# Order of scatters and gathers in GpSimd's list of the first experts

**Profile.** The page is one execution under the profiler, slowest core; times in us unless marked ns, Lnnn a source line. Parts: engine busy times, 40 slices in busy tenths (PEclk is TensorE's granted clock), DMA queues, the critical chain, the costliest instruction groups (busy, mean ns, idle before and its releaser), DMA issues. The chain is left out here.

```text
span 1029.0 us, 30690 instructions
## 1 busy us (share of the span) xinstructions
PE 793.5 (77%) x9969; PEld 587.7 (57%) x9969; DVE 738.2 (72%) x2232; ACT 496.9 (48%) x1719; POOL 551.6 (54%) x950
## 2 busy tenths in 40 slices
PE   1999998999954888449999999999971149888780
PEld 1777777777731565327767667667650126665560
DVE  2789999999968333237888888888878784765434
ACT  1777777777730122027676676676750005233320
POOL 2576444444322477366676676676610065777772
PEclk9999999999976799769999999999995559999985
DMA  5122211111122143034243333332210022565758
GB/s 145 56 80 70 74 70 68 68 68 68 66 73 66 48 127 108 4 95 132 100 132 96 124 125 96 125 122 97 93 59 3 19 70 64 162 191 156 209 147 241
DMA packets 98743, 100.83 MB, mean 98 GB/s; under 512 B 24510, under 2 KB 76076, under 8 KB 98658
## 3 DMA queue, kind: packets, MB, share of 16 engines
q1 hardware_dynamic: 92002, 90.09, 28.3%
q0 software_dynamic: 6656, 9.66, 3.4%
HBM read 60.84 MB, written 44.17 MB: 102 GB/s over the span
## 5 line engine op out<-in xcount | busy, mean ns | idle before, releaser
L543 ACT ACTIVATE P<-bank,mx 128x120 f32<-128x120 f32 x1024 | 276.5, 425 | 43.7 <-DVE mx L780 43.6
L448 PE MATMUL bank<-ident,P 128*120 128x128 f32 x1024 | 165.3, 284 | 32.7 <-ACT P L543 31.2
L780 DVE TENSOR_REDUCE mx<-bank 128x4 f32<-128x480 f32 x256 | 149.7, 647 | 6.6 <-PE bank L435 4.3
L448 PEld LDWEIGHTS bank<-ident,P 128*120 128x120 f32 x1024 | 106.8, 137 | 77.2 <-ACT P L543 42.9
L607 POOL TENSOR_SCALAR rs<-mv 128x1 f32<-128x1 f32 x128 | 28.7, 224 | 173.4 <-DVE mv L762 173.3
L464 PE MATMUL bank<-PT,Vb 120*32 120x128 f32 x2048 | 105.9, 279 | 0.0
L1554 POOL DMA_INDIRECT xg<-token_rows,tokens x64 | 65.3, 1020 | 71.5 <-DVE tokens L1608 49.8
L464 PE MATMUL bank<-PT,headcols 120*32 120x128 f32 x2048 | 102.9, 273 | 0.0
L634 POOL TENSOR_TENSOR Qm<-qf,qmask 128x512 f32<-128x512 f32 x64 | 66.7, 1042 | 65.8 <-ACT qf L527 64.2
L425 PE MATMUL bank<-bp,identb 128*128 128x480 bf16 x384 | 99.7, 371 | 1.2 <-POOL bp L626 1.2
L1564 POOL DMA_INDIRECT expert_sums<-y,sum_rows x64 | 73.1, 1142 | 26.4 <-issue 18.6
(11 more groups left out here) (239 smaller groups left out, 1797.5 us busy)
## 6 DMA issues: line engine op xcount, KB each, us to landing
expert_sums<-zeros SPq DMA_DIRECT2D x32, 512.0 KB, 3.5
choice_rows<-zeros SPq DMA_DIRECT2D x32, 384.0 KB, 2.4
yrows<-choice_rows SPq DMA_DIRECT2D x32, 384.0 KB, 3.1
XT<-expert_sums SPq DMA_DIRECT2D x16, 512.0 KB, 7.0
XS<-expert_sums SPq DMA_DIRECT2D x16, 512.0 KB, 6.4
w<-in_w13T SPq DMA_DIRECT2D x8, 704.0 KB, 4.2
token_rows<-payload SPq DMA_DIRECT2D x32, 128.0 KB, 1.7
ctx<-in_ctxT SPq DMA_DIRECT2D x64, 60.0 KB, 1.9
```

What stands on the lines that cost most here:

```text
L448: mm = nc.tensor.transpose(TB[r % 2][0:KV, S * j:S * j + S], t.P[:, r, j, :], t.ident[:])
L543: e = nc.scalar.activation(t.P[:, r, j, :], heads(SC[r])[:, j, :], ACT.Exp, bias=t.mx[:, G * r + j:G * r + j + 1], scale=-1.0)
L780: ve.tensor_reduce(t.mx[:, G * r:G * r + G], heads(SC[r]), AX.X, ALU.min).then_inc(ev.mins, 1)
```

**Timings so far.**

| | before |
|---|---|
| median of 3 runs | 1030.63 us |
| the profiled execution | 1030.82 us |
| its span | 1029.0 us |
| PE busy | 793.5 us (77%) |
| DVE busy | 738.2 us (72%) |
| POOL busy | 551.6 us (54%) |
| ACT busy | 496.9 us (48%) |
| mean granted clock | 0.906 of full speed |

**Computes.**

```python
scores = softmax(xf @ gate_w.T)                       # xf: 4096 tokens x 128
_, idx = top_k(scores + gate_b, 6)
weights = take_along_axis(scores, idx, axis=1)
flat_e = idx.reshape(-1)
order = argsort(flat_e)
se = flat_e[order]
pos = arange(T * 6) - starts[se]
tok = order // 6
xb = zeros((64, 64, 128)).at[se, pos].set(xf[tok], mode='drop')
h = silu(einsum('ecd,eid->eci', xb, w1)) * einsum('ecd,eid->eci', xb, w3)
yb = einsum('eci,edi->ecd', h, w2)
valid = (pos < 64)
contrib = yb[se, minimum(pos, 63)]
y = zeros_like(xf).at[tok].add(contrib * (weights.reshape(-1)[order] * valid)[:, None])
z = silu(xf @ ws1.T) * (xf @ ws3.T) @ ws2.T           # shared expert
x = x + tanh(g_ffn[0]) * (y + z)
```

**Patch.** In GpSimd's loop over the groups, the call that issues the four scatters of group g now stands ahead of the call that issues the four gathers of group g + 2.

```diff
             fetch(0)
             fetch(1)
             for g in range(NG):
+                place(g)
                 if g + 2 < NG:
                     fetch(g + 2)
-                place(g)
             for u in range(2):
                 pool.wait_ge(placed[u], 64 * (NG // 2))
```

**Effect.** The edit hardly moved the run time (+0.26%).

The changed kernel takes 1033.53 us (median of 33 runs), the kernel before 1030.81 us in the same comparison (33 runs). The ratio is 1.0026, with a 95% interval of 1.0017 to 1.0036: the change costs 2.7 us, between 1.8 and 3.7 us. The profiled execution took 1033.83 us, its span 1032.1 us. Single executions of each kernel spread over 6 to 7 us, so differences between two traces are read stage by stage and not from the spans.

What follows compares the result with a forecast made beforehand. TensorE's sequence of one group after another was taken to set the stage's time; delays of 3 x 1.3 = 3.9 us plus 0.5 us in the last group gave 1030.6 + 4.4 = 1035.0 us, between 1031.8 and 1039.5.

Steps and rivals of the forecast that it cites:

- the slack of over 10 us: Between each group's gathers and TensorE's transposes: over 10 us to spare before the change, lost when gathers go one group later.
- The first term that was mis-sized: the time from landing to transposes: Third group: 0.6 us semaphore plus 0.4 us first weight load after the gather's landing; transposes at 367.8 us, 1.3 us late.
- The second: how often the delay comes: In the run of eight groups: 1.3 us at every second group, three times, 3.9 us, passed on through GpSimd's scatters.
- the way to a much slower time: Weight loads released by TensorE slip later, stretching last gathers' landing by another 1 us or more per group; about 1038 us.
- The third: the last group: Last group's gathers: a shorter turn from transposes to scatters, but no weight load beside them; only 0.5 us added.

Runs made afterwards that it cites:

- the single pause: The kernel before, with only the last group's gathers behind the scatters of the group two earlier, two fills between: ratio 1.0008 (1032.33 us against 1031.45 us).

**Why the time rose by 2.7 us, and where the forecast of 4.4 us was off.**

The main cause: in the new order the gathers of a group go out one group later, and the last of the four lands just when TensorE wants to transpose its rows. GpSimd comes to its issue only 9.2 us after the start of the scatters ahead of it (361.99 - 352.83 in the third group), the weight loads of the next group are in flight beside it, and it takes 3.9 to 4.8 us to land in place of 2.1 to 2.8 us. TensorE then waits for it in the fourth to seventh group, 0.27 + 0.41 + 0.49 + 0.25 = 1.42 us. This is shown from both sides. With the weight loads held back until the gathers had landed, and GpSimd's order as changed, the last gather of a four landed in 2.8 us or less where the trace has it, the period of the groups went back to 10.88 us and the kernel took 1.0004 times the time before (0.9992 to 1.0016, where the changed kernel has 1.0017 to 1.0036). With two of the four gathers put ahead of the scatters again, the landings stayed at up to 4.4 us but had 2.4 us to spare, and the time was 1.0002 times that before. With the gathers one more group late it was 91 us more, in one execution.

**What was forecast rightly.** That TensorE's sequence of groups sets the stage's time; that no work is added or removed; that the slack of over 10 us (9.0 us in the last group) turns into a race with the last gather; that nothing gets earlier, since the first scatters wait for their outputs (VectorE's scaling releases them at 352.83 us, after 15.75 us of idle time); and that the weight loads are what makes the landing slow. The time forecast was 1035.0 us, and 1033.53 us lies in its range of 1031.8 to 1039.5 us. The total is nearer than its parts: the stage lost 1.67 us in the trace where the forecast had 4.4 us, and the rest of the measured 2.7 us, 1 us, comes from something the forecast did not have. That the total came out so near is in part luck.

**The first term that was mis-sized: the time from landing to transposes.** The forecast added 0.6 us for the semaphore and 0.4 us for the first weight load to the landing, and so had the third group 1.3 us late. The trace shows 0.1 us or less: the last gather issued at 394.89 us landed 4.8 us later, at 399.7 us, and the transposes began at 399.78 us. The other 0.3 us came from a landing of 4.3 us; the third group's last gather, issued at 361.99 us, took 3.9 us and came at 365.9 us, just before its transposes were due (365.97 us). It cost nothing.

**The second: how often the delay comes.** The forecast had three delays of 1.3 us, at every second group, 3.9 us, handed on by GpSimd's scatters to the gathers of two groups on, with a landing fixed at 4.3 us. The trace has four small ones, one behind the other, and another path hands them on: the weight loads. TensorE releases both loads of a group, of 704 and of 352 KB. After the transposes at 388.41 us the second one started at 395.29 us, 6.9 us later, its last packet ended at 398.94 us, the last gather of the sixth group landed at 399.7 us, and its transposes began at 399.78 us. View of windows of the changed kernel, while the 352 KB move and right behind them (stretch, its length, PE, PEld, DVE, ACT and POOL busy us with counts, granted clock, DMA share, GB/s):

```profile
396.20:398.90 2.70, 2.70 (x18) 1.85 (x17) 0.75 (x1) 0.00 (x0) 1.59 (x2) 1.00 0.63 164
399.00:399.70 0.70, 0.46 (x2) 0.00 (x0) 0.00 (x0) 0.20 (x1) 0.40 (x2) 1.00 0.03 12
```

In the third to the seventh group of the changed kernel, and in the five fours of gathers beside loads in the kernel before, the last gather landed 0.6 to 0.9 us after the last packet of the 352 KB load. So a group that starts late makes the loads late, these the last gather, and that the next group. The landing grew with it, from 3.9 us in the third group to 4.8 us in the sixth. That the last gather ends with the second load and not the first is read from the packets; the experiments held both back or left both out. The forecast named this drift as the way to a much slower time, 1 us or more per group; it is there, with under 1 us in all.

**The third: the last group.** 0.5 us was added for its gathers. They took 2.1 us, with no weight load beside them, and its transposes waited for nothing (9.17 against 9.16 us). What came here was another loss, 0.34 us: the granted clock fell from 2.4 to 1.2 GHz under the last output matmuls. In the kernel before it stood at 2.4 GHz from 344.9 to 426.8 us, and these matmuls were done at 425.7 us. In the changed kernel it stood there from 344.2 to 426.1 us. The delayed matmuls began at 425.51 us, after TensorE had waited 1.40 us for VectorE, the clock fell in their midst, and they took 1.43 in place of 1.09 us.

**What stays open.** The stage accounts for 1.67 us in the one trace of each kernel (1.33 us up to the last transposes, since the first period was 0.10 us shorter, and 0.34 us behind them); the measured 2.7 us has its lower bound at 1.8 us. Some 1 us of it has no shown cause. The restart of the attention behind the stage also differed: in the changed kernel TensorE's mean granted clock there was 0.58 of full speed, in the kernel before 0.65. View of windows of the kernel before and of the changed one, 429 to 470 us (columns as above):

```profile
429.00:470.00 41.00, 18.17 (x175) 12.40 (x176) 13.29 (x26) 10.34 (x35) 25.98 (x52) 0.65 0.29 85
```

```profile
429.00:470.00 41.00, 17.14 (x117) 10.61 (x118) 11.84 (x23) 8.30 (x27) 25.04 (x48) 0.58 0.28 83
```

In the kernels with the loads held back and with two gathers ahead the clock of this stretch was 0.62, with the single pause 0.64. Seven times GpSimd adds up the scattered rows for the first sequences of the attention (the expert sums); from the first to the seventh of these sums it took 46.04 us in the changed kernel, 44.56 us in the kernel before, and 45.38, 45.27 and 44.23 us in the kernels with the loads held back, with two gathers ahead and with a single pause of 0.85 us in the last group. From the first transposes to the seventh sum that makes 145.0 us in the changed kernel, 141.9 us in the kernel before, and 142.6 and 142.7 us in the first two of the three others. The kernel with the single pause ended the stage later than the kernel before, and had no slower restart. Whether the changed kernel's slow restart belongs to the change or to that one execution isn't settled.

Beside this stands what the Trainium skill says in "DMA: Bandwidth & Descriptors", section "Issuing engines are not separate DMA queues": transfers started by different engines end up on the same 16 DMA engines and interleave there. The traces agree: the gathers have GpSimd's queue and the weights SyncE's, and yet the last gather takes 3.9 to 4.8 us beside the loads, 2.1 to 2.8 us when they are held back, and as little when they are left out, with one exception of 3.6 us. The same page, in "Anatomy of one DMA — SWDGE (gpsimd) path", gives a DMA a fixed cost of about 2.0 us; the quiet gathers here land in 2.1 us and more.

**What to carry to other kernels.**

In a list that one engine works through in order, swapping two calls inside the loop can be a change of prefetch distance and nothing else: here [gathers 0, 1, 2, scatter 0, ...] became [gathers 0, 1, scatter 0, gathers 2, ...], and 9 to 11 us of slack became none. Count the distance from the last transfer of a batch to its first reader, take the landing time from the stretch where other loads are in flight (4.3 us here and not 2.1 us), and allow for those loads moving with their releaser: here the engine that waited for the gather also released the loads that slowed the next one, so a delay came again in every group. If the order is wanted, holding the bulk loads back until the small urgent transfers have landed, or moving only half of the batch, restores the time.

**What the runs showed of the hardware that was not expected.**

- TensorE's transposes began within 0.1 us of the landing of the last gather that they waited for.
- The last of four gathers, issued within half a microsecond of the 352 KB load (0.03 us after it in the third group, 0.40 us before it in the sixth), landed 0.6 to 0.9 us after the last packet of that load.
- The granted clock fell about 1 us after the stage's last matmul in the kernel before (426.8 against 425.7 us), but 0.8 us before the end of these matmuls in the changed kernel (426.1 against 426.9 us), when TensorE had been busy 3.3 of the 4 us from 420 to 424 us and idle no longer than 1.40 us since. It had stood at the full level for 81.9 us in both, and in all the others with a 10.88 us period.
- With a pause of some 9 us in every group, TensorE was granted half the clock for 13.7 us of most turns of 23 to 24 us; the stage grew by 91 us, where its seven waits for gathers (8.9 to 10.6 us each) sum to 66 us.
- One gather took 3.6 us with no weight load in flight. A packet of 16 KB on the instruction queue, 0.96 us long, ran just when the gather's data moved, and three of the gather's packets came only behind it.
